# Two expert stages of a graph network: router products in split f32r, the store of the normed rows on SyncE's queue, an earlier signal for the first weight parts

### What is the reference?

```python
x = x + _L1_ffn_ref(_layernorm(x)[None], Wr, br, W1, b1, W2, b2)[0]     # stage L1_ffn
x = x + _L2_gnn_ref(_layernorm(x), adj, ...)
x = x + _L2_ffn_ref(_layernorm(x)[None], Wg, Wgu, bgu, Wd, bd)[0]       # stage L2_ffn

def _L1_ffn_ref(x, Wr, br, W1, b1, W2, b2):
    t = x.reshape(-1, 256)
    gates = softmax(t @ Wr + br)                                        # the router: 256 x 8
    top_vals, top_idx = top_k(gates, 2)
    top_vals = top_vals / top_vals.sum(-1, keepdims=True)
    ...
    for e in range(8):
        h = relu(t @ W1[e] + b1[e])                                     # 256 x 1024
        out = out + combine[:, e:e + 1] * (h @ W2[e] + b2[e])           # 1024 x 256

def _L2_ffn_ref(x, Wg, Wgu, bgu, Wd, bd):
    topw, topi = top_k(xf @ Wg, 2);  topw = softmax(topw)
    ...
    g, u = split(xf @ Wgu[e] + bgu[e]);  out += comb[e] * ((silu(g) * u) @ Wd[e] + bd[e])
```

### Which lines change?

- Router: the router's weights and the turned rows are each split into a high part in the type f32r and the rest. ScalarE writes the high parts (`router_parts[..., 0, :]`, `mturned`), VectorE the rests (`router_parts[..., 1, :]`, `mturned_lo`), which it didn't do before. Each tile has four products with 16 moving columns (both router parts side by side) where it had two float32 products with 8; VectorE adds the two halves of the sums, one step more. A tile pair's products stand three turns behind its turning in TensorE's order, where it was two, and the ring's banks come free on VectorE's signal `item_lo`.
- Store: `store_rows` moves from ScalarE, behind its copies, to SyncE, behind the last up weights and ahead of the down weights. It waits for the normed rows.
- Signal: VectorE signals when `slot_expert` is written; ScalarE begins the split of the first up weights on that, where it waited for `placed`, at the end of VectorE's chain.

```diff
@@ -244,8 +244,10 @@
         bias_down1 = m("bias_down1", [P, D])
         router_raw = m("router_raw", [P, KD, E])
         router_b = m("router_b", [P, E])
+        router_parts = m("router_parts", [P, KD, 2, E], F32R)
         m_at = m.at
-        mturned = m("mturned", [P, KD, NP])
+        mturned = m("mturned", [P, KD, NP], F32R)
+        mturned_lo = Area(m_at + 4 * 4608)("mturned_lo", [P, KD, NP], F32R)
         m2 = Area(m_at)
         w_up_hi = m2("w_up_hi", [P, KD, 1024], F32R)
         w_up_lo = m2("w_up_lo", [P, KD, 1024], F32R)
@@ -459,7 +461,7 @@
             bias_loaded = sem("moe_bias_loaded")
             item_ready = sem("moe_item_ready")
             item_hi = sem("moe_item_hi")
-            logits = sem("moe_logits")
+            item_lo = sem("moe_item_lo")
             gap = sem("moe_gap")
             gap_exp = sem("moe_gap_exp")
             chosen = sem("moe_chosen")
@@ -1406,8 +1408,8 @@
         H_CHUNKS_OF = {"L1_ffn": 2, "L2_ffn": 1}
         SPLIT_DOWN = {"L1_ffn": True, "L2_ffn": False}
         moe_counts = dict(w_loaded=16 * E, down_loaded=16 * E, item_ready=len(TURNS) + 1, item_hi=len(TURNS),
-                          logits=1, gap=1, gap_exp=1, chosen=1, counted=1, placed=1, rows_stored=16, hot_ready=2, mapped=1,
-                          sources_ready=1, x_turned=SLOTS, w_hi=2 * SLOTS, w_lo=2 * SLOTS, xt_hi=SLOTS,
+                          item_lo=len(TURNS), gap=1, gap_exp=1, chosen=1, counted=1, placed=1, rows_stored=16, hot_ready=2, mapped=1,
+                          sources_ready=2, x_turned=SLOTS, w_hi=2 * SLOTS, w_lo=2 * SLOTS, xt_hi=SLOTS,
                           xt_lo=SLOTS, h_ready=2 * SLOTS, silu_kept=0, h_kept=2 * SLOTS, h_turned=2 * SLOTS, ht_hi=SLOTS,
                           ht_lo=SLOTS, ht_kept=SLOTS, down_hi=SLOTS, down_lo=SLOTS, y_ready=SLOTS, y_kept=SLOTS, y_scaled=NG)
         for i, x in enumerate(moe_layers):
@@ -1461,19 +1463,21 @@
 
             def tile_logits(k):
 
-                pe.wait_ge(s.item_hi, begun["item_hi"] + k + 1)
+                pe.wait_ge(s.item_lo, begun["item_lo"] + k + 1)
                 for t in range(TURNS[k], min(TURNS[k] + 2, TILES)):
-                    for kb in range(KD):
-                        ins = pe.matmul(psum[:, 7, t * E:(t + 1) * E], mturned[:, kb, t * P:(t + 1) * P], router_raw[:, kb, :],
-                                        start=kb == 0, stop=kb == KD - 1)
+                    for i in range(2 * KD):
+                        ins = pe.matmul(psum[:, 7, t * 2 * E:(t + 1) * 2 * E],
+                                        (mturned, mturned_lo)[i // KD][:, i % KD, t * P:(t + 1) * P],
+                                        router_parts[:, i % KD].rearrange("p c e -> p (c e)"), start=i == 0, stop=i == 2 * KD - 1)
                 return ins
 
             pe.wait_ge(s.r_loaded, begun["r_loaded"] + (32 if x == "L1_ffn" else 16))
             for k, i in enumerate(TURNS):
-                ring_free(pe, s.item_hi, k, begun["item_hi"])
+                ring_free(pe, s.item_lo, k, begun["item_lo"])
                 turn_tensor(pe, i, k, rows_base).then_inc(s.item_ready, 1)
-                if k >= 2:
-                    tile_logits(k - 2)
+                if k >= 3:
+                    tile_logits(k - 3)
+            tile_logits(len(TURNS) - 3)
             tile_logits(len(TURNS) - 2)
             tile_logits(len(TURNS) - 1).then_inc(s.item_ready, 1)
 
@@ -1585,11 +1589,12 @@
 
         def moe_scalar(a, x, inst):
             s, begun = ml[x], mb[x]
+            a.wait_ge(s.r_loaded, begun["r_loaded"] + (32 if x == "L1_ffn" else 16))
+            a.copy(router_parts[:, :, 0, :], router_raw[:])
             for k, i in enumerate(TURNS):
                 a.wait_ge(s.item_ready, begun["item_ready"] + k + 1)
                 src, cols = turn_source(i, k)
                 a.copy(mturned[:, :, cols], src).then_inc(s.item_hi, 1)
-            store_rows(a, x, rows_at[x])
             a.wait_ge(s.gap, begun["gap"] + 1)
             a.activation(best[:, :, 3], best[:, :, 2], ACT.Exp).then_inc(s.gap_exp, 1)
 
@@ -1655,7 +1660,7 @@
                     split_down(k, first)
                 keep_h(k)
 
-            a.wait_ge(s.placed, begun["placed"] + 1)
+            a.wait_ge(s.sources_ready, begun["sources_ready"] + 1)
             a.wait_ge(s.w_loaded, begun["w_loaded"] + 16 * E)
             up_hi(0, 0, 0)
             up_hi(0, 1, 0)
@@ -1688,13 +1693,19 @@
             def rows(ap, width=E):
                 return ap.to_broadcast([P, TILES, width])
 
+            for k, i in enumerate(TURNS):
+                v.wait_ge(s.item_hi, begun["item_hi"] + k + 1)
+                if k == 0:
+                    vstep(v, v.tensor_tensor(router_parts[:, :, 1, :], router_raw[:], router_parts[:, :, 0, :].bitcast(F32),
+                                             ALU.subtract))
+                src, cols = turn_source(i, k)
+                v.tensor_tensor(mturned_lo[:, :, cols], src, mturned[:, :, cols].bitcast(F32), ALU.subtract).then_inc(s.item_lo, 1)
             v.wait_ge(s.item_ready, begun["item_ready"] + len(TURNS) + 1)
             v.wait_ge(s.r_loaded, begun["r_loaded"] + (32 if x == "L1_ffn" else 16))
-            src = psum[:, 7, 0:TILES * E].rearrange("p (t e) -> p t e", e=E)
-            ins = v.tensor_tensor(logits[:], src, router_b[:].rearrange("p (o e) -> p o e", o=1)
-                                  .to_broadcast([P, TILES, E]), ALU.add)
-            ins.then_inc(s.logits, 1)
-            v.wait_ge(s.logits, begun["logits"] + 1)
+            src = psum[:, 7, 0:TILES * 2 * E].rearrange("p (t c e) -> p t c e", c=2, e=E)
+            vstep(v, v.tensor_tensor(logits[:], src[:, :, 0, :], router_b[:].rearrange("p (o e) -> p o e", o=1)
+                                     .to_broadcast([P, TILES, E]), ALU.add))
+            vstep(v, v.tensor_tensor(logits[:], src[:, :, 1, :], logits[:], ALU.add))
 
             for which, (frm, hot) in enumerate(((logits, first), (rest, second))):
                 vstep(v, v.tensor_reduce(best[:, :, which], frm[:], AX.X, ALU.max))
@@ -1755,7 +1766,8 @@
                                      ALU.is_ge))
             vstep(v, v.tensor_reduce(slot_f[:], slot_ge[:], AX.X, ALU.add))
 
-            vstep(v, v.tensor_scalar(slot_expert[:], slot_f[:], E - 1.0, None, ALU.min))
+            v.tensor_scalar(slot_expert[:], slot_f[:], E - 1.0, None, ALU.min).then_inc(s.sources_ready, 1)
+            v.wait_ge(s.sources_ready, begun["sources_ready"] + 1)
             v.wait_ge(s.mapped, begun["mapped"] + 1)
 
             vstep(v, v.tensor_copy(mapped[:], psum[:, 6, 0:2 * SLOTS].rearrange("p (c k) -> p c k", c=2)))
@@ -1911,7 +1923,7 @@
                 ins.then_inc(s.bias_step, 1)
                 p.wait_ge(s.bias_step, BIAS_STEPS["split"])
             p.wait_ge(s.rows_stored, begun["rows_stored"] + 16)
-            p.wait_ge(s.sources_ready, begun["sources_ready"] + 1)
+            p.wait_ge(s.sources_ready, begun["sources_ready"] + 2)
             load(0, 0)
             load(1, 1)
             p.wait_ge(s.placed, begun["placed"] + 1)
@@ -2519,6 +2531,7 @@
                         load_biases(sp)
                     for e in range(up_ahead[x], E):
                         load_up(sp, x, e)
+                    store_rows(sp, x, rows_at[x])
                     for e in range(E):
                         load_down(sp, x, e)
                     after = NEXT[x]
```

### What does the profiler show before the change?

The page is one execution under the profiler, slowest core; times in us unless marked ns, Lnnn a source line. Parts: engine busy times, 40 slices in busy tenths (PEclk is TensorE's granted clock), DMA queues, the critical chain, the costliest instruction groups (busy, mean ns, idle before and its releaser), DMA issues.

```text
span 1293.2 us, 20096 instructions
## 1 busy us (share of the span) xinstructions
PE 1089.7 (84%) x6480; PEld 953.2 (74%) x6481; DVE 822.6 (64%) x1799; ACT 560.8 (43%) x911; POOL 418.7 (32%) x341
## 2 busy tenths in 40 slices
PE   5669997499999936895699997499989995888998
PEld 4548997388888835895477775489978984778886
DVE  7875565588888857775666664745554676554443
ACT  1123333177777724661465653433342343443110
POOL 2041331256777614523133332022302333061011
PEclk9969998599999976895799999799999997889999
DMA  8402833734444450607011112422114212041000
GB/s 303 161 12 94 328 110 94 252 110 134 128 132 134 133 163 20 260 7 244 25 47 43 49 41 68 140 68 87 35 65 171 73 35 102 1 123 32 25 33 29
DMA packets 63385, 132.94 MB, mean 103 GB/s; under 512 B 9638, under 2 KB 40508, under 8 KB 62548
## 3 DMA queue, kind: packets, MB, share of 16 engines
q1 hardware_dynamic: 47444, 90.49, 20.6%
q0 software_dynamic: 13024, 38.66, 9.9%
q10 hardware_dynamic: 2848, 2.88, 0.6%
HBM read 110.18 MB, written 21.83 MB: 102 GB/s over the span
## 4 chain that ended last, share of the span: by engine, by line
PE 60%; issue 17%; DVE 10%; DMA 5%; POOL 4%; ACT 2%; SPq 1%; POOLq 0%; DVEq 0%; ACTq 0%
PE psum L573 14%; PE psum L575 13%; PE psum L574 13%; PE psum L1553 7%; PE psum L752 3%; POOL probs L1070 3%; PE psum L1536 3%; PE psum L1177 2%; DVE normed L597 1%; PE psum L1514 1%; DMA x_rows<-normed 1%; PE psum L1529 1%; PE psum L1467 1%; POOL sorted_rows L2440 1%; PE psum L624 1%
## 5 line engine op out<-in xcount | busy, mean ns | idle before, releaser
L1070 POOL TENSOR_TENSOR probs<-probs,adj_rows 128x1354 f32<-128x1354 f32 x33 | 96.0, 2909 | 253.6 <-ACT probs L833 253.6
L970 DVE TENSOR_TENSOR pt_lo<-psum,pt_hi 128x512 fp32r<-128x512 f32 x132 | 81.0, 640 | 140.3 <-ACT pt_hi L863 140.2
L1778 DVE TENSOR_TENSOR w_up_lo<-expert_w,w_up_hi 128x1024 fp32r<-128x1024 f32 x116 | 140.3, 1225 | 42.1 <-ACT w_up_hi L1606 34.6
L573 PE MATMUL psum<-values_hi,pt_hi 128*128 128x256 f32 x484 | 141.9, 293 | 14.1 <-DVE pt_lo L970 14.0
L863 ACT CAST pt_hi<-psum 128x512 fp32r<-128x512 f32 x132 | 68.1, 551 | 183.3 <-PE psum L752 177.4
L1606 ACT CAST w_up_hi<-expert_w 128x1024 fp32r x116 | 121.4, 1048 | 47.0 <-DVE target_row L1768 27.0
L575 PE MATMUL psum<-values_hi,pt_lo 128*128 128x256 f32 x484 | 137.1, 283 | 0.0
L574 PE MATMUL psum<-values_lo,pt_hi 128*128 128x256 f32 x484 | 136.6, 282 | 0.0
L1553 PE MATMUL psum<-expert_w,ht_rest 128*128 x464 | 109.8, 379 | 0.8 <-ACT ht_rest L1637 0.8
L1886 POOL DMA_INDIRECT y_rows<-slot_y,target_row x58 | 57.3, 988 | 161.7 <-DVE slot_y L1817 113.7
L573 PE MATMUL psum<-w_up_hi,xt_hi 128*128 128x512 f32 x232 | 104.1, 449 | 0.8 <-issue 0.5
(11 more groups left out here) (409 smaller groups left out, 2939.4 us busy)
## 6 DMA issues: line engine op xcount, KB each, us to landing
adj_rows<-in_adj SPq DMA_DIRECT2D x30, 677.0 KB, 4.8
expert_w<-in_L_ffn_W SPq DMA_DIRECT2D x16, 1024.0 KB, 11.0
expert_w<-in_L_ffn_Wgu SPq DMA_DIRECT2D x8, 1024.0 KB, 9.1
adj_t_rows<-in_adj_t SPq DMA_DIRECT2D x10, 677.0 KB, 8.3
gathered<-y_rows SPq DMA_DIRECT2D x8, 512.0 KB, 5.7
expert_w<-in_L_ffn_Wd SPq DMA_DIRECT2D x8, 512.0 KB, 11.4
routed_raw<-in_f_routed_out SPq DMA_DIRECT2D x4, 1024.0 KB, 9.5
mask_dram<-mask_bias SPq DMA_DIRECT2D x10, 338.5 KB, 5.8
```

Source lines behind the costliest of these rows:

```text
L573: eng.matmul(o, lhs[0], rhs[0], start=start, stop=False)
L970: v.tensor_tensor(pt_lo[:, n_ % NPT, 0:w_ * P], psum[:, turn_bank(x, n_), 0:w_ * P], pt_hi[:, n_ % NPT, 0:w_ * P].bitcast(F32), ALU.subtra ...
L1070: ins = p.tensor_tensor(probs[:, r % NPROB, 0:N], probs[:, r % NPROB, 0:N], adj_rows[:, r % NADJ, :], ALU.mult)
L1778: v.tensor_tensor(up_lo_of[x][parity][:, :, cols], up_w[:, e, :, cols].rearrange("p o k n -> p (o k) n"), up_hi_of[x][parity][:, :, cols]. ...
```

### How long did it take before?

| what | us |
|---|---|
| time, median of 3 runs (lowest to highest) | 1292.91 (1292.48 to 1294.66) |
| the profiled execution's own time | 1294.92 |
| span of its profile | 1293.2 |
| TensorE busy | 1089.7 (84%) |
| VectorE busy | 822.6 (64%) |
| ScalarE busy | 560.8 (43%) |
| GpSimd busy | 418.7 (32%) |
| mean granted TensorE clock, as a share of the full one | 0.911 |

### What did the forecast say?

The prediction took the serial work in the two expert stages' heads to set the end time, with weight loads pacing the router. Terms 0.28 + 0.28 - 1.6, about -1.0 us, gave 1291.9 us; range 1285.0 to 1294.0.

### Did it help?

The kernel needs nearly the same time, 0.42% more.

| kernel | median us (lowest to highest, runs) | ratio to before, 95% interval |
|---|---|---|
| before | 1290.88 (1285.71 to 1295.06, 20) | |
| with the change | 1295.85 (1288.34 to 1303.84, 20) | 1.0042, 1.0026 to 1.0057 |

A forecast was written before the change was run, and what follows sets the result against it.

The forecast's parts named there:

- VectorE's 11.79 us of waiting: Router in the expert stages' heads: VectorE waited 11.79 us there before, so its new subtractions fit without cost.
- nothing else runs in the heads: Heads of the two expert stages: nothing else runs there, so time saved there is saved at the end.
- Products at the old pace: Router: 44 f32r loads per stage go at the float32 loads' 0.21 us, so the router ends where it did.
- the way to a clear gain: Router: f32r loads with few columns at half the old pace, up to 4.5 us per stage, about 1284.5 us; three in ten.
- The store: Second expert stage: stored rows land in time, removing VectorE's 1.60 us wait, minus 1.6 us; nothing won in the first.
- The risk named in the forecast: First expert stage: down weights, later by some 4 us, double the first gather's roughly 3.7 us; about 1296 us.
- The early signal: First weights' split starts sooner, but ScalarE already sat idle 2.24 us before the first gathered rows: nothing gained.
- a router that ends where it did: Router in both expert stages: 44 loads at the old pace, so its end does not move.
- 0.28 us for the second addition: Router: VectorE's second addition of logits costs one step more, about 0.28 us per stage.

### Why was the prediction wrong?

Forecast were 1291.9 us, about 1 us less than the 1292.91 us known for the kernel before; measured were 1295.85 us against 1290.88, 0.42% more (0.26 to 0.57%).

**The main cause.** The split router put steps of VectorE into TensorE's way, and in the second expert stage those steps stand still while GpSimd works. There GpSimd splits the expert biases just when the rows are normed. With the change the norm took 4.81 us (3.69 before), the router's rest (its weights less their high part) 2.51 us (0.17 in the first expert stage, where GpSimd is idle), and TensorE could not begin its products until both were done: the first logits came 18.86 us behind the first normed row instead of 14.49, 4.4 us later. In two more traces of the split router in this order, one of them with the store put back, the norm took 7.24 us, the rest 1.13 us, and the logits came after 19.91 us. With the float32 router put back and the rest of the change kept, the norm was held up as long (7.21 us) and the logits still came after 14.49 us, since TensorE had turned rows to multiply in the meantime and did not stop; that kernel's ratio to before was 1.0001.

The size is shown best by two kernels with the split router and the store on ScalarE, timed on one chip. In the second one only this was changed, in the second expert stage: VectorE works out the router's rest ahead of GpSimd's passes, and these are held back behind the norm. The time fell from 1295.62 to 1287.82 us, the ratio to before from 1.0034 (1.0012 to 1.0056) to 0.9986 (0.9968 to 1.0004), and the logits came after 15.44 us instead of 19.91, 4.5 us sooner. With the same two edits and the store on SyncE they came after 13.46 us, but in that trace the granted clock was 1.00 when the products began and 0.50 in the other, so the 2 us between the two kernels go with that execution's clock and not with the edits. (Where the store stands makes no difference to the logits: in the other order they came after 19.91 us with either.)

**The step that failed** is the sentence that VectorE's 11.79 us of waiting leave room for the new subtractions, with the premise that nothing else runs in the heads. That room was read from the first expert stage alone, and it was taken for room to work. In the second, VectorE's idle time before was GpSimd's working time. The trace of before shows no conflict, because in that run GpSimd's passes began 3.40 us behind the first normed row, when the norm was all but over, and VectorE then had nothing to do until the logits. What the forecast left out is that GpSimd works in that stretch (its casts and subtractions, 9.4 us in a row) and that the new step, like the norm, has all its operands in SBUF.

**Products at the old pace: right at the same clock.** Twenty-eight took 5.79 us, 0.207 us each, where the granted clock was 0.50 (1.2 GHz), as the float32 ones did. So the way to a clear gain that the forecast gave three chances in ten, f32r loads at half the old pace, did not come (its 44 x 0.1 us per stage is 4.4 us, not 4.5). Not foreseen: in several traces with the split router the granted clock rose in the middle of the first head, while TensorE was turning rows and multiplying them without a pause, in one of them to 0.93 of the full 2.4 GHz over four microseconds; eight products then took 0.79 us, and the logits came 12.3 us behind the first normed row instead of 15.4. This was seen there in four of six traces with the split router and in neither of two with the float32 one. Why it rises was not settled, and with so few traces it is not shown that the router is the reason.

**The store: the term was right, the side effect was not.** With the store on SyncE VectorE's wait of 1.60 us is gone; in the trace of the kernel with the float32 router `slot_hot` came 1.56 us sooner. Its time does not show it (1.0001, 0.9985 to 1.0017). The risk named in the forecast, that the down weights, now loaded later, run into the first gather, came true in the three traces in which the store was on SyncE and the router ended early: the gather took 5.95 us there against 3.0 to 3.8 otherwise, and the 3 us won by the router were mostly lost. With the two edits named above and the store on SyncE the kernel was at 1.0024 (1.0009 to 1.0040); with the store back on ScalarE as well, at 0.9986 (0.9968 to 1.0004), where the change itself was at 1.0045 on the same chip. For this risk the forecast named about 1296 us, and 1295.85 us were measured: that is luck. In one trace of the changed kernel the gather took 3.25 us and did not suffer; in another it took 5.95 us, behind a router that had ended 3.2 us sooner, so that this head was still no longer than before (35.41 against 36.07 us).

**The early signal** brought nothing, as forecast: ScalarE then sat idle 3.22 us ahead of the first gathered rows instead of 2.24.

**The size.** The term that was missing is 4.4 us in the second head (18.86 against 14.49 us to the logits): TensorE stood 4.20 us for VectorE, of which the held-up rows are 1.12 us (4.81 - 3.69) and the held-up step 2.34 us (2.51 - 0.17). About 0.9 us are the split router's own: with neither rows nor step held up, and the granted clock at 0.50 as before, the logits still came 0.95 us later than before (15.44 against 14.49), 0.45 us of it a wait for VectorE's first subtraction. So a router that ends where it did, as forecast, came true in the first stage alone. With 0.28 us for the second addition and the 1.60 us of the store taken off, the second head is 3.05 us longer, as its gathered rows show (38.72 against 35.67 us). Both heads together are 2.8 us longer in one trace of the changed kernel and 3.4 us in another; the measured medians differ by 5.0 and 5.4 us.

**Open.** The kernel with the two edits but the store on SyncE has heads 3.0 us shorter than before in its trace, some of it by that execution's clock, and still took 0.24% longer (1291.49 against 1288.95 us). Its mean granted clock over the runs was 0.9122, against 0.9146 before and 0.9141 with the float32 router. Among the 22 runs of the kernel before on that chip, 0.001 of the clock goes with about 0.9 us, so the lower clock would go with some 2 us (an estimate); which of the two brings the other is not shown. In the change's own runs the clock was 0.9108, and 0.9150 in the kernel that has the two edits and the store back; that one has the split router too, so a split router does not always go with a lower clock. The traces do not show where in the program the rest is lost: from the first gathered rows of the first expert stage to the norm of the next layer it took 239.3 us before, 235.8 with the change and 238.8 with the two edits. The time of the kernel without the bias passes (1.0061, 6 runs at a mean clock of 0.9085, heads as long as before within 0.2 us) is not explained either.

### What carries over to other kernels?

Idle time of an engine in the profile is room only if nothing that runs beside it takes what the new work needs: before putting a VectorE step ahead of TensorE, look at what GpSimd does in that very stretch, in every stage that runs the code and not in one. Put a small step that others wait for ahead of such a stretch, or hold the other engine's work back until it is done. And a transfer that is moved up pushes back those behind it in the same queue: see which gather then meets them once the head in front of it gets shorter. When a stretch comes out shorter in one trace, compare the granted clock in it before the edit is given the credit.

### What did the runs show of the hardware?

Some of VectorE's steps stood until an instruction of GpSimd's on SBUF had ended. A subtraction of VectorE on 128x16 numbers in SBUF took 0.17 us alone, and 2.51 and 1.13 us when it met GpSimd passes of 2.60 and 1.25 us; it ended within 0.05 us of them. Normed rows, 0.41 us each, were held up in the same way, even by a mere fill of 1.16 us on GpSimd (eleven rows in 4.83 us instead of 3.65). Four subtractions that take one operand from PSUM took 2.48 us during such passes and 2.60 us without them: these were not touched (each took 0.68 to 0.69 us in either). GpSimd lost little: its passes of 2.60 us took up to 2.68, and its cast of 1.25 us up to 1.54 where it met normed rows.

The Trainium skill states this in "SBUF — State Buffer", section "Who interferes with whom": the two engines have a pair of ports in common, held for a whole instruction, and a VectorE step with two inputs in SBUF contends with a GpSimd instruction that reads SBUF, while one with at most one SBUF input outside the two-port modes does not. The traces agree, with 2.51 us against 0.17 for the first kind and 2.48 against 2.60 for the second. The normed rows have one such input and were held up all the same; in which mode they ran no run here shows.

A gather of 128 rows took 5.93 to 5.96 us while the core's DMA moved some 350 GB/s, the down weights streaming all the time (three traces). It took 3.25 and 3.77 us where the last of these transfers ended within the gather (188 and 231 GB/s), and 3.04 to 3.69 us where they were through (47 to 70 GB/s, three traces).
